# Gated cross-attention with a routed feed-forward layer: row maxima in runs of 512 keys, maxima ahead of keys, compact reciprocals, split value tiles

### What does this kernel compute?

```python
BATCH, SEQ, D, CTX, HEADS = 16, 256, 128, 1601, 16
x = x + tanh(g_xattn) * (softmax(q @ k.T / sqrt(8)) @ v, heads joined, @ dense_w.T + dense_b)
#   q from layernorm(x), k and v from ctx_1024 (16, 1601, 128), 16 heads of depth 8
x = x + tanh(g_ffn) * ffn(layernorm(x))
#   ffn: 8 experts of width 64, the best 2 by sigmoid score, plus one shared expert, GELU
```

### What was edited?

Row scores come in 3 runs of 512 keys and one rest of 65 keys; the rests of four head pairs share one unit, so a step has 26 units instead of 32. On GpSimd and on the DMA queue the maxima of the next step go before the keys of batch `b + 2`, whose store moves to the odd steps. The sums of the softmax are gathered as a compact 128 x 32 tile, inverted there, and spread over the rows by a round trip through DRAM (`r_dram`). The values of a key tile are two units (`V`) of 256 columns each, one for each head of a pair; where the plan has them side by side they are issued as one of 512 (`W`). A prologue projects the first keys and queries, the keys of batch 0 being split on VectorE run by run; normalising and adding the bias move from VectorE to GpSimd, the biases of the experts become rows of the shared expert's second weight, the 4 outputs of a feed-forward chunk are each computed in two pieces (`y`, `c`), and the plan is a new one.

```diff
-RUN = 401
-RUN0 = [400 * i for i in range(4)]
+RUN, RUNS = 512, CTX // 512
+REST = CTX - RUN * RUNS
...
-S_AHEAD = 12
+FULL = GP * QTILES * RUNS
+SUNITS = FULL + QTILES
+S_AHEAD = 10
...
 PLAN = (
-    "SPSVSPSaSPVSPbPSSaSPVPSSPVPSbPVPSVSPSaSPVPSbPSSPVPSaSPSVSaPVSPbPSSPVPSbSPSVPSSPVS",
...
+    "SkSPVVPSkSPSkSPVVPSVPSVPSVPSVPSVPSVPSVPVSPyPSVVSPcSPVVPSSTkSPVVPSVPSVPSVPSVPdSPVVPVVPS",
+    "vSPSVVSPvSPVVSPyPcSPVVPSVVSPyPSfcPSVVPSfSPVVSPVVSPyPcSPVVSPSvPVVPSSTvVPSVPSVPSVPSVPVSPSVPVS",
+    "PVPSVPSkVPVSPSVPVPSVPSVPSfSPVVPSkSPVVPSVPSVPSVPSVSPVSPVSPSVVPSffffTfSPSVVvSPSkSPVVPSkSPVVP",
+    "dSPvSPSVVSPvSPVVPSVPSVPSVPSvVPSVPSVPSVPSVPSVPSVPSqSSPVVPqSPVVTPSVPSVPSVPSVPSVPSVPSVVP",
 )
...
+PROLOGUE = [("A", ("K", 0, i)) for i in range(4)] + [("A", ("QT", 0, 0)), ("A", ("QP", 0, 0))]
...
 # sync: move_outputs
                 od = o_dram[h].rearrange("(j r) q -> j r q", r=32)
+                sp.dma_start(den[64 * h:64 * h + 64, :],
+                             od[:, 16, :].rearrange("j (m q) -> j m q", q=32)).then_inc(o_in[h], 16)
                 for side in range(2):
...
                     sp.dma_start(num[to, :], od[:, 8 * side:8 * side + 8, cols]).then_inc(o_in[h], 16)
-                    sp.dma_start(den[to, :], od[:, 16:24, cols]).then_inc(o_in[h], 16)
+            def spread_sums(b):
+                sp.wait_ge(den_done, b + 1)
...
+                sp.dma_start(r_dram.rearrange("m s q -> (m s q)").rearrange("(p q) -> p q", q=32),
+                             den[:, :]).then_inc(r_written, 16)
+                sp.wait_ge(r_written, 16 * (b + 1))
...
+                for side in range(2):
+                    sp.dma_start(den_all[64 * side:64 * side + 64, :],
+                                 r_dram[:, side].unsqueeze(1).broadcast_to([2 * GP, DH, SEQ])).then_inc(r_in, 16)
...
+            load(vctx, ctx_t[0]).then_inc(vctx_in, 16)
+            store_keys(0)
+            load_context("K", kctx, 1, kctx_in)
+            store_queries(0)
+            load_operands(0)
             for s in range(FIRST, LAST + 1):
                 b = s // 2
+                if 0 <= s - 1 < STEPS:
+                    move_outputs(s - 1)
+                if s % 2 == 1 and b + 2 < BATCH:
+                    store_keys(b + 2)
                 if 0 <= s + 3 < STEPS:
                     load_operands(s + 3)
-                if 0 <= s - 1 < STEPS:
-                    move_outputs(s - 1)
...
-                if s % 2 == 0 and 0 <= b + 2 < BATCH:
-                    store_keys(b + 2)
-                if chunk_of(s, Q_FIRST) is not None:
-                    store_queries(chunk_of(s, Q_FIRST))
+                if s % 2 == 0 and 0 <= b - 1 < BATCH:
+                    spread_sums(b - 1)
...
                 if 0 <= s + 1 < STEPS:
                     move_maxima(s + 1)
+                if s % 4 == 3 and 0 < (s + 5) // 4 < CHUNKS:
+                    store_queries((s + 5) // 4)
...
 # gpsimd: the loop over the steps
                 if s % 2 == 0 and 0 <= b - 1 < BATCH:
+                    divide(b - 1)
...
-                    split3(k_chain, 4 * (b + 2), k_t[:, :], [k_parts[:, i, :] for i in range(3)])
...
                 if 0 <= s + 1 < STEPS:
-                    pool.wait_ge(a_taken, a_done(s, "T"))
...
-                    split3(m_chain, 4 * (s + 1), nm_t[:, :], [nm_parts[:, i, :] for i in range(3)])
+                    split_maxima(s + 1)
+                if s % 2 == 0 and b + 2 < BATCH:
+                    split_keys(b + 2)
...
 # tensor: row_scores
+                if i < FULL:
+                    p, t, c = i // (QTILES * RUNS), i // RUNS % QTILES, i % RUNS
+                    parts = [(p, 0, RUN * c, RUN)]
+                else:
+                    t = i - FULL
+                    parts = [(p, REST * p, RUN * RUNS, REST) for p in range(GP)]
...
 # tensor: values
-                pe.wait_ge(a_taken, score_done(GP * n + GP - 1))
+                    pe.wait_ge(a_taken, score_done(GP * n + GP - 1))
+                cols = slice(SEQ * sides[0], SEQ * (sides[-1] + 1))
                 for i in range(GP):
                     j, unit = PAIR_OF[i], GP * n + i
-                    pe.matmul(o_ps[32 * j:32 * j + 32, :], v_op[s // 2 % 2][0:KEYS[t], t, GP * (s % 2) + j, :],
-                              probs[0:KEYS[t], unit % PB, :], start=(t == 0), stop=(t == KTILES - 1))\
-                      .then_inc(p_used, 1)
+                    last = pe.matmul(o_ps[32 * j:32 * j + 32, cols], v_op[s // 2 % 2][0:KEYS[t], t, GP * (s % 2) + j, :],
+                                     probs[0:KEYS[t], unit % PB, cols], start=(t == 0 and sides[0] == 0),
+                                     stop=(t == KTILES - 1), skip_group_check=True)
+                    if sides[-1] == 1:
+                        last.then_inc(p_used, 1)
...
 # vector
+            def split_run(i):
+                dve.wait_ge(a_taken, a_done("K", 0, i))
...
+                dve.tensor_copy(parts[0], whole).then_inc(k_first, 1)
...
+            def invert_sums(b):
+                for h in range(2):
+                    dve.wait_ge(o_in[h], 16 * OUT_DMAS * (b + 1))
+                dve.reciprocal(den[:, :], den[:, :]).then_inc(den_done, 1)
```

More of the change, by code:

```diff
@@ L137, with sequence @@
[L137 to L145, removed]
+    "SkSPVVPSkSPSkSPVVPSVPSVPSVPSVPSVPSVPSVPVSPyPSVVSPcSPVVPSSTkSPVVPSVPSVPSVPSVPdSPVVPVVPS",
+    "vSPSVVSPvSPVVSPyPcSPVVPSVVSPyPSfcPSVVPSfSPVVSPVVSPyPcSPVVSPSvPVVPSSTvVPSVPSVPSVPSVPVSPSVPVS",
+    "PVPSVPSkVPVSPSVPVPSVPSVPSfSPVVPSkSPVVPSVPSVPSVPSVSPVSPVSPSVVPSffffTfSPSVVvSPSkSPVVPSkSPVVP",
+    "dSPvSPSVVSPvSPVVPSVPSVPSVPSvVPSVPSVPSVPSVPSVPSVPSqSSPVVPqSPVVTPSVPSVPSVPSVPSVPSVPSVVP",
+)
+def sequence(letter, phase):
+    before = {"v": [phase - 1] if phase % 2 else [], "k": [phase - 1] if phase % 2 else [],
+              "f": list(range(1, phase)), "y": [0] if phase == 1 else [], "c": [0] if phase == 1 else []}
+    return sum(PLAN[p].count(letter) for p in before.get(letter, []))
@@ new lines, in order @@
+def order(s):
+    phase, b, events = s % 4, s // 2, []
+    count = {letter: sequence(letter, phase) for letter in "kvqfyc"}
+    scores = iter(range(SCORE_PAIRS * s, SCORE_PAIRS * (s + 1)))
+    values = iter(range(2 * (KTILES * s - 1), 2 * (KTILES * (s + 1) - 1)))
+    maxima = iter(range(SUNITS * (s + 1) + S_AHEAD, SUNITS * (s + 2) + S_AHEAD))
+    for letter in PLAN[phase]:
+        n = count.get(letter, 0)
+        if letter in count:
+            count[letter] += 1
+        if letter == "P":
+            n = next(scores)
+            if 0 <= s < STEPS:
+                events.append(("P", n))
+        elif letter == "V":
+            n = next(values)
+            if 0 <= n < 2 * KTILES * STEPS:
+                if events and n % 2 and events[-1] == ("V", n - 1):
+                    events[-1] = ("W", n // 2)
+                else:
+                    events.append(("V", n))
+        elif letter == "S":
+            n = next(maxima)
+            if 0 <= n < SUNITS * STEPS:
+                events.append(("S", n))
+        elif letter == "T":
+            if 0 <= s + 1 < STEPS:
+                events.append(("A", ("T", s + 1, 0)))
+        elif letter == "k":
+            if 0 < b + 2 < BATCH:
+                events.append(("A", ("K", b + 2, n)))
+        elif letter == "v":
+            if 0 <= b + 1 < BATCH:
+                events.append(("A", ("V", b + 1, n)))
+        elif letter == "q":
+            c = (s + 5) // 4
+            if 0 < c < CHUNKS:
+                events.append(("A", (("QT", "QP")[n], c, 0)))
+        elif letter == "f":
+            c = (s - 4 - phase) // 4
+            if 0 <= c < CHUNKS:
+                events.append(("A", ("FH", c, n - 3) if n >= 3 else (("FT", "FL", "FG")[n], c, 0)))
+        elif letter in "yc":
+            c = (s - 8 - phase) // 4
+            if 0 <= c < CHUNKS:
+                events.append(({"y": "Y", "c": "Z"}[letter], ("FY", c, n)))
+        elif 0 <= b - 1 < BATCH:
+            events.append(("B", ("D", b - 1, 0)))
+    return events
@@ new lines, with step_of, ring_a, slots_b @@
+PROLOGUE = [("A", ("K", 0, i)) for i in range(4)] + [("A", ("QT", 0, 0)), ("A", ("QP", 0, 0))]
+ORDER = {s: order(s) for s in range(FIRST, LAST + 1)}
+def step_of(unit):
+    return next(s for s in ORDER if any(u == unit for _, u in ORDER[s]))
+def ring_a():
+    at, n = {}, 0
+    for kind, unit in PROLOGUE + [event for s in ORDER for event in ORDER[s]]:
+        if kind in "AP":
+            at[unit] = n
+            n += 2 if kind == "P" else 1
+    return at
+def slots_b():
+    slot, free, own, last, held, n = {}, {}, {}, [0] * BB, None, 0
+    for kind, unit in [event for s in ORDER for event in ORDER[s]]:
+        unit = ("S", unit, 0) if kind == "S" else unit
+        if kind in "SBY":
+            slot[unit] = min((i for i in range(BB) if i != held), key=lambda i: last[i])
+            free[unit] = last[slot[unit]]
+            if kind == "Y":
+                held = slot[unit]
+        if kind in "SBZ":
+            n += 1
```

(198 more changed lines are left out.)

387 lines of the change are left out of this document (162 added, 225 removed), and 4 rows, old and new, of the table A_UNITS.

### What did one profiled run look like?

The page is one execution under the profiler, slowest core; times in us unless marked ns, Lnnn a source line. Parts: engine busy times, 40 slices in busy tenths (PEclk is TensorE's granted clock), DMA queues, the critical chain, the costliest instruction groups (busy, mean ns, idle before and its releaser), DMA issues.

```text
span 1657.9 us, 26852 instructions
## 1 busy us (share of the span) xinstructions
PE 1296.2 (78%) x10019; PEld 461.3 (28%) x10019; DVE 1102.3 (66%) x1459; ACT 1111.1 (67%) x1996; POOL 381.7 (23%) x270
## 2 busy tenths in 40 slices
PE   1377686858897888969899688968899688898765
PEld 0022222222232223323233223323233222332123
DVE  5386586858686677848677586848677585888011
ACT  1016585848885697747977488748977588778741
POOL 6313031130413032030323023130322113000101
PEclk9558898979799798979899797989989797999685
DMA  4962435453643345453443545443543545301001
GB/s 139 192 134 54 99 66 105 103 106 70 134 87 77 84 91 105 84 128 59 117 87 64 109 111 105 85 108 71 124 84 66 111 91 105 66 17 37 11 17 32
DMA packets 66899, 146.42 MB, mean 88 GB/s; under 512 B 9225, under 2 KB 33490, under 8 KB 66770
## 3 DMA queue, kind: packets, MB, share of 16 engines
q1 hardware_dynamic: 66770, 144.72, 41.2%
HBM read 88.04 MB, written 56.65 MB: 87 GB/s over the span
## 4 chain that ended last, share of the span: by engine, by line
PE 53%; ACT 11%; DVE 8%; POOL 7%; issue 7%; DMA 7%; SPq 6%; POOLq 0%; ACTq 0%; DVEq 0%
PE o_ps L633 20%; PE a_ps L618 14%; ACT probs L454 9%; PE b_ps L602 7%; DVE run_max L772 6%; SPq L328 5%; PE a_ps L563 4%; DMA m_dram<-nm_parts 2%; PE a_ps L559 2%; POOL k_t L394 2%; DMA o_dram<-o_s 2%; POOL k_parts L398 2%; POOL k_parts L392 2%; POOL k_parts L396 2%; PE b_ps L583 1%
## 5 line engine op out<-in xcount | busy, mean ns | idle before, releaser
L772 DVE TENSOR_REDUCE run_max<-b_ps 128x2 f32<-128x802 f32 x1024 | 969.6, 988 | 380.9 <-PE b_ps L602 370.0
L454 ACT ACTIVATE probs<-a_ps 128x512 f32<-128x512 f32 (+1 forms) x1664 | 901.0, 594 | 317.5 <-PE a_ps L618 313.2
L618 PE MATMUL a_ps<-q_op,k_op 51*128 51x256 bf16 (+1 forms) x3328 | 346.3, 288 | 246.3 <-ACT probs L454 131.4
L633 PE MATMUL o_ps<-probs,v_op 128*32 128x512 f32 (+1 forms) x3328 | 475.8, 646 | 0.7 <-issue 0.3
L602 PE MATMUL b_ps<-k_op,q_op 48*128 48x401 bf16 x2048 | 348.5, 359 | 51.8 <-DVE run_max L772 27.4
L618 PEld LDWEIGHTS a_ps<-q_op,k_op 51*128 51x128 bf16 (+1 forms) x3328 | 120.1, 98 | 595.1 <-ACT probs L454 415.7
L602 PEld LDWEIGHTS b_ps<-k_op,q_op 48*128 48x128 bf16 x2048 | 100.9, 97 | 312.9 <-DVE run_max L772 237.3
L422 POOL TENSOR_TENSOR attn<-num,den 128x256 f32<-128x256 f32 x16 | 11.6, 727 | 448.8 <-DVE den L808 448.8
L633 PEld LDWEIGHTS o_ps<-probs,v_op 128*32 128x32 f32 (+1 forms) x3328 | 67.2, 111 | 109.9 <-issue 73.1
L392 POOL TENSOR_TENSOR nm_parts<-nm_t,one 8x256 bf16<-8x256 f32 x32 | 19.3, 603 | 333.5 <-ACT nm_t L484 333.5
L756 DVE SCALAR_TENSOR_TENSOR y_s<-b_ps,tgf,x_s 128x128 f32<-128x128 f32 x32 | 11.2, 351 | 116.4 <-PE b_ps L585 116.4
(11 more groups left out here) (92 smaller groups left out, 694.4 us busy)
## 6 DMA issues: line engine op xcount, KB each, us to landing
k_op<-k_dram SPq DMA_DIRECT2D x64, 600.4 KB, 9.4
k_dram<-k_parts SPq DMA_DIRECT2D x32, 600.4 KB, 7.0
kctx<-ctx_t SPq DMA_DIRECT2D x16, 800.5 KB, 4.6
vctx<-ctx_t SPq DMA_DIRECT2D x16, 800.5 KB, 4.6
k_dram<-k_parts SPq DMA_DIRECT2D x32, 400.2 KB, 7.1
o_dram<-o_s SPq DMA_DIRECT2D x32, 256.0 KB, 7.7
g_all<-g_dram SPq DMA_DIRECT2D x16, 512.0 KB, 5.8
k_dram<-k_parts SPq DMA_DIRECT2D x32, 200.1 KB, 6.7
```

What stands on the lines that cost most here:

```text
L454: act.activation(probs[0:keys, unit % PB, :], a_ps[at % AB][0:keys, :], ACT.Exp, scale=SCALE).then_inc(a_taken, 1)
L618: last = pe.matmul(a_ps[(at + side) % AB][0:KEYS[t], SEQ * a:SEQ * a + SEQ], k_op[buf][rows, slot, 128 * t:128 * t + KEYS[t]], q_op[buf][r ...
L633: pe.matmul(o_ps[32 * j:32 * j + 32, :], v_op[s // 2 % 2][0:KEYS[t], t, GP * (s % 2) + j, :], probs[0:KEYS[t], unit % PB, :], start=(t == ...
L772: dve.tensor_reduce(run_max[:, t, :, p, c:c + 1].rearrange("q v o -> q (v o)"), b_ps[at % BB][:, :, 0:RUN], AX.X, ALU.max).then_inc(b_take ...
```

### What were the times without the change?

| | before |
|---|---|
| time, median of 3 | 1653.06 us (1650.62 to 1654.22) |
| profiled execution, its own time | 1659.64 us |
| its span | 1657.9 us |
| mean granted TensorE clock | 0.873 of full speed |
| TensorE matmul busy | 1296.2 us, 78% |
| ScalarE busy | 1111.1 us, 67% |
| VectorE busy | 1102.3 us, 66% |
| GpSimd busy | 381.7 us, 23% |

### Faster or slower?

New time over old: 0.8672, so faster.

The changed kernel takes 1435.45 us (median, 1426.99 to 1438.19) against 1653.64 us before: a ratio of 0.8672, 95% interval 0.8632 to 0.8712, 13% faster. The forecast was 1535 us, between 1470 and 1605: the direction held, and the gain was almost twice the 118 us forecast.

A forecast was written before the change was run, and what follows sets the result against it. TensorE, with its waits at the heads of steps, was taken to bound the kernel: 1653 - 95 - 20 - 30 + 30, plus 12 for new waits, gave 1550 us, and 1535 with a better clock; range 1470 to 1605.

The forecast's parts named there:

- The maxima's wait: TensorE's 9 long waits for the maxima's round trip through DRAM, 114.1 us: about 95 us expected back from maxima before keys.
- VectorE off the path: VectorE's savings were said to lie off the path; TensorE was taken to bound the kernel.
- New waits: Waits added by the change, such as for the new round trip of the reciprocals: 12 us added to the time.
- The halves: Value tiles, roughly half of 416 split: about 30 us off short waits, against 0.14 x 208 = 30 us of cost.
- the short waits: TensorE's many short waits for ScalarE's probabilities, 131.4 us in all: half tiles between score pairs should shorten them about 30 us.
- The other way that the forecast priced: Half value tile costing as much as a whole: 119 us come back, no short-wait gain, 1667 us; slower given 0.06.
- The start: Waits of 22.3 us for normalised queries and 20.3 us for first operands: reordering was estimated to gain 20 us.
- A slightly better clock: Granted clock, slightly better with fewer long pauses: the forecast time goes from 1550 to 1535 us.
- Row scores: nothing for TensorE: Row scores on TensorE keep their columns (64 x 401 before, 48 x 512 + 16 x 65 after a step): no gain.
- the shares of 78, 67 and 66%: Busy shares of TensorE, ScalarE and VectorE, which the forecast read as those of the middle of the run.

### Why the forecast had the direction and missed the size

The main cause of the gain is the order of issue. With only the maxima ahead of the keys and the outputs ahead of the operand loads, the kernel before took 1511.45 us: 140.5 us less, against 218.2 us for the whole change. Splitting 112 value tiles on top took off another 26.3 us (1485.18 us), and in the changed kernel, where 200 are split, making them whole costs 42.3 us. That leaves some 50 us between 1485.18 and 1435.45 us, which no run isolated. The order was tried in the kernel before alone; what it is worth in the changed kernel was not measured.

**The maxima's wait: about 95 of 114 us were to come back.** The mechanism was right: GpSimd's split of the keys and the keys' stores stood ahead of the maxima. Moving the maxima alone took the wait from 114.1 to 1.4 us, but the time fell by 75.0 us, because a wait for row maxima grew from 27.4 to 90.6 us. In the kernel before, with its long waits, VectorE had waited 2.6 us for the sums. Now the outputs' store queued behind the operand loads, the reciprocals waited 60.1 us for it, and the row maxima, which VectorE takes in program order, queued behind the reciprocals. The forecast had put VectorE off the path.

**New waits were to cost 12 us.** This is the step that failed first. The forecast put the queue's other reorder, outputs ahead of loads, at nothing and the compact reciprocals' round trip at a cost. The reorder was worth 65.5 us on top of the maxima's: with it, VectorE's wait for the sums is 3.3 us and TensorE's for the row maxima 36.6 us. In the changed kernel the same 256 KB store lands in a median of 2.1 us. The landings of its issues in the kernel before, with the maxima moved alone, with the outputs moved too, and in the changed kernel:

```profile
o_dram<-o_s SPq DMA_DIRECT2D x32, 256.0 KB, 7.7
```

```profile
o_dram<-o_s SPq DMA_DIRECT2D x32, 256.0 KB, 10.0
```

```profile
o_dram<-o_s SPq DMA_DIRECT2D x32, 256.0 KB, 5.0
```

```profile
o_dram<-o_s SPq DMA_DIRECT2D x32, 256.0 KB, 2.1
```

A store has no more bytes in one kernel than in another; what the edits changed is what was issued ahead of it. The Trainium skill, "DMA: Bandwidth & Descriptors", section "Queues, rings and completion order", says that each DMA engine consumes a ring's descriptors in ring order; the landings agree with that: 10.0 us where the four operand loads stand ahead of the store, 5.0 us where they stand behind it.

**The halves: 30 us from the short waits, 30 us for the split, nothing net.** The gain was a third of what it is: made whole again, the tiles bring back 97.4 us of waits. The cost was right by luck. A tile was taken for 125.1 / 218 = 0.57 us by counting four records a tile where there are eight; its matmuls are busy for 1.10 to 1.15 us. A quarter of the wrong 0.57 us is 0.14 us a split, and from start to start a split does add 0.14 us; in busy time of the values' matmuls it adds 0.21 us, 44.4 us in all, and in TensorE's whole busy time 20.8 us. The other way that the forecast priced, a half as dear as a whole, is ruled out: 0.65 against 1.10 us (its price, 208 x 0.57 us, had the same miscount in it). The gain was guessed without looking where the short waits sit. Summing the timeline's waits for probabilities by what stood between the two score pairs:

| what stands in the gap | before | both orders, 112 split | changed, all tiles whole | changed |
|---|---|---|---|---|
| row scores alone, mostly one unit or two | 188 times, 68.4 us | 81, 23.6 | 183, 86.8 | 11, 4.9 |
| nothing | 41, 37.2 us | 13, 9.3 | 32, 22.1 | 15, 10.4 |
| whole value tile | 14, 23.3 us | 14, 23.3 | 1, 1.4 | 1, 1.4 |
| all others, the rest of the sum | 2, 2.5 us | 13, 16.3 | 8, 4.1 | 1, 0.3 |

ScalarE takes 901.9 / 832 = 1.08 us for the two exponentials of a pair (each lasts 0.594 us, and they overlap). A pair of score tiles (0.39 us) and one unit of row scores (0.34 us) don't fill that, so TensorE waits; with a whole value tile of 1.07 us the gap is overfull, and then it is ScalarE that waits for scores (203.6 us with whole tiles, 127.4 us with halves). Half a tile in each gap evens it out. The changed kernel's timeline (start us, duration) shows the rhythm, a pair every 1.1 us and no wait of TensorE; ScalarE ran ten exponentials there in 5.54 us without a pause:

```profile
440.49 0.39 PE L757 MATMUL a_ps<-q_op,k_op 51*128 51x256 bf16 x4
440.72 0.38 PE L741 MATMUL b_ps<-k_op,q_op 48*128 48x512 bf16 x2
441.03 0.64 PE L775 MATMUL o_ps<-probs,v_op 128*32 128x256 f32 x8
441.60 0.39 PE L757 MATMUL a_ps<-q_op,k_op 51*128 51x256 bf16 x4
```

The places matter: with 96 of 144 second halves one pair too late, so that the exponentials waited for their buffers, the kernel before became 2.1% slower (1.5 to 2.8%).

The third row of the table has another cause. Each of its 14 waits in the kernel before ends about 2 us after the start of a table load of ScalarE, as it goes back from the GELU to the exponential. So in the kernel before (ScalarE's load for the exponential starts at 425.58 us):

```profile
L454 ACT ACT_TABLE_LOAD x28 | 35.9, 1283 | 0.5
```

```profile
424.10 1.06 PE L633 MATMUL o_ps<-probs,v_op 128*32 128x512 f32 x8
427.53 0.61 PE L618 MATMUL a_ps<-q_op,k_op 51*128 51x256 bf16 x4 [2.36 <-ACT probs L454]
```

**The start: 20 us were to come back.** The first copy of an output comes 30.1 us earlier, but 21.6 us of that already came with the maxima moved in the kernel before (177.8 to 156.2 us), as one of the long waits lay in the first step. With both orders and 112 tiles split it stood at 152.6 us, in the changed kernel at 147.7; the first exponential went from 118.4 to 113.6 us with the orders alone and to 111.5 us in the changed kernel. So the prologue brought some 2 to 5 us, not 20.

**A slightly better clock: 15 us.** The direction was right and the size a third. With the two orders alone TensorE runs the same 10019 matmuls, and its busy time falls by 42.0 us while the mean granted clock rises from 0.873 to 0.926. Before, and with the two orders:

```profile
PE 1296.2 (78%) x10019; PEld 461.3 (28%) x10019; DVE 1102.3 (66%) x1459; ACT 1111.1 (67%) x1996; POOL 381.7 (23%) x270
```

```profile
PE 1254.2 (83%) x10019; PEld 446.6 (30%) x10019; DVE 1116.3 (74%) x1459; ACT 1109.9 (73%) x1996; POOL 381.6 (25%) x270
```

The trace of the kernel before shows why. Behind a wait of 15.59 us, up to 356.52 us, the clock was at its lower level, 1.2 of 2.4 GHz: a score pair took 0.61 us and a value tile 1.93 us, further on 0.39 and 1.07 us. So a long wait costs more than its own length. The window has elapsed us, then busy us of PE, PEld, DVE, ACT and POOL with counts, granted clock, DMA share, GB/s:

```profile
357.00:361.00 4.00, 4.00 (x22) 1.35 (x19) 1.75 (x2) 2.62 (x5) 0.00 (x0) 0.50 1.05 178
```

```profile
356.52 0.61 PE L618 MATMUL a_ps<-q_op,k_op 51*128 51x256 bf16 x4 [15.59 <-DMA q_op<-m_dram]
357.39 1.93 PE L633 MATMUL o_ps<-probs,v_op 65*32 65x512 f32 x8
...
364.71 0.39 PE L618 MATMUL a_ps<-q_op,k_op 51*128 51x256 bf16 x4
365.21 1.07 PE L633 MATMUL o_ps<-probs,v_op 128*32 128x512 f32 x8
```

**Row scores: nothing for TensorE, as their columns stay.** Their matmuls take 325.6 us in the changed kernel, 340.3 us with the two orders and 344.1 us with 112 tiles split as well, so the fewer, longer runs did save some 15 to 18 us.

One reading of the forecast was off without moving its sum: the shares of 78, 67 and 66% are those of the whole span, not of its middle (84, 74 and 72% from 580 to 787 us).

**What stays open.** The last step, from both orders with 112 tiles split to the changed kernel, is 46.4 us of the profiled spans: 20.2 us less busy TensorE and 26.2 us less idle. The traces show candidates, and none was tried alone. ScalarE's table loads fall from 58 to 16 (1.283 us each), because the feed-forward units now stand together. Of the 72.5 us of waits for probabilities left before this last step, 39.5 us end within 2.6 us of the start of a table load; in the changed kernel 1.4 us do, and no more when its tiles are all whole. This is the largest candidate, and no step of the forecast counted it. More tiles are split (200 instead of 112), and the row scores are shorter. Against these stand 37.6 us more waiting for the keys' context and 19.1 us more for the maxima: in odd steps the changed kernel's queue puts the operand loads and both contexts ahead of the maxima, and SyncE waits 150.9 us for their store to land, up to 12.6 us at a time, where it waited 84.4 us before this last step. Other orders of the changed kernel's queue were not tried, nor were the compact reciprocals or the outputs' move by themselves.

### What carries over to other kernels?

Where one queue issues all transfers, look which small ones have a consumer close behind (sums, maxima, outputs on their way to a reduction) and try them ahead of the large loads for later steps, all of them: here the first reorder gave 75.0 us and uncovered a second wait, and both gave 140.5. When two engines alternate, look at which gaps the waits follow, and cut the filler to the size of the gap; a piece may be delayed only up to the use of the buffer that it frees. Count the records of an instruction before dividing a group's busy time by them.

### What was unexpected on the hardware?

- A reciprocal on VectorE is dear per element: 128 x 256 took 1747 ns, 128 x 32 took 345 ns, that is 6.3 ns per element of a row, against 1.04 ns for a maximum (802 elements 988 ns, 1024 elements 1218 ns).
- Four float32 matmuls of 256 columns side by side were busy for 0.65 us and of 512 columns for 1.10 us: by these two times 0.21 us a piece do not shrink with the columns. From start to start it is 0.57 and 1.00 us, that is 0.14 us a piece.
- Each change of ScalarE between the exponential and the GELU took a table load of 1283 ns; the 58 loads of the kernel before took 74.4 us of ScalarE.
